# A fused attention and MLP block: the first level of the triangular inverse made one sequence ahead, and the down products regrouped

## The chip, the cores and the metric

The kernel runs on one core of a Trainium2 chip. The metric is the time of the whole program on the device in microseconds (us), as the median of several runs.

## The reference, cut to what matters

There are 32 sequences of 512 tokens with 256 channels, all in float32. For each sequence:

```python
x  = x + attn(layernorm(x))       # attn: a delta block and an MLP, each with its own layernorm
x  = x + ffn(layernorm(x))        # ffn: gate and up (256 -> 768), silu(gate) * up, down (768 -> 256)

def delta(x, ...):
    q, k, v = split(x @ gates_w + gates_b)
    k = k / norm(k)
    A = tril(k @ k.T, -1) + eye(T)
    u = solve_triangular(A, v, lower=True)
    y = (q @ k.T) @ (lr * u)
    return y @ out_w + out_b
```

The triangular system of 512 rows is solved in blocks of 128 tokens. Each diagonal block of 128 is inverted from the inverses of its four blocks of 32, in three levels.

## The kernel before, in words

A first part (to 255 us) makes the Gram matrices of all sequences and stores them in DRAM. The main part, to which the change belongs, runs over the 32 sequences, `i` = 0 to 31. Each engine has a body (`pe_body` L1248, `act_body` L1473, `dve_body` L1734, `pool_body` L1869), called once for each `i` (`overlapped`, L996), in which the order of the work is written out by hand. A body does three things interleaved: the attention of sequence `i` (`att`, `i` below 32), the MLP and the FFN's gate and up of sequence `i - 1` (`mlp`, from `i` = 1), and the FFN's down products of sequence `i - 2` (`down`, from `i` = 2). "Sequence `i`" below means the body of that `i`. Engines wait for each other by semaphores alone; `after` waits only from a certain `i` on.

The parts around the change:

- **Inverse of the diagonal blocks.** The inverses of the 32x32 blocks come from DRAM, as they are in `xinv` and transposed in `xT32`: four DMAs each (`load_inv`, L1941), signalled by `inv_in`. The first level (`pe_level`, L1023) multiplies `xT32` with the diagonal of the Gram matrix in `gg`: four matmuls of 96 columns in fp32, which the profile shows as eight commands "L1026". VectorE masks the result into `p1` (`masked`, L1582). Then come three row blocks: `pe_row_block` (L1037) multiplies `p1` and `xinv` (`f` = 1, 2, 3), and `row_block` on VectorE copies the result back into `xinv` (L1592), on which the next row block waits.
- **Block solve.** For block `j` = 3, 2, 1, 0: `pe_zstep` (L1048) makes z from `wt` and `xinv`; ScalarE copies it as `z_hi` (L1426), VectorE makes `z_lo` (L1647); `pe_wstep` multiplies z with the Gram blocks `gl_hi`, `gl_lo`; `pe_bt` multiplies it with `xhm_hi`, `xhm_lo`. `pe_bt` waits for `xhm_lo` before block 3. fp32 values are split into a high and a low fp32r part, and three products are made of each pair (L184).
- **xh, xhm, gl.** ScalarE normalizes `xt` into `xh` (four copies, L1498, order 3, 0, 1, 2), makes `xhm_hi` of the whole (L1528) and `gl_hi` of the Gram blocks (L1510). GpSimd makes the low parts `gl_lo` (L1902) and `xhm_lo` (L1908).
- **Transposes** of the MLP's input (t2) and of the FFN's input x3 (t3), both L1020, in fp32.
- **Down products** (`pe_down`, L1137, matmuls L1144): for each of four token blocks `j`, six hidden blocks `h`, each with a high (`hh`) and a low part (`hl`). `hl` of `h` = 0 to 3 is made by GpSimd at the end of the body before (L1933), `hl` of 4 and 5 by GpSimd at the begin (L1886).
- **Gate and up** (`pe_gate_up`, L1129), six hidden blocks at the end of a body.
- **Inverses of 32x32 blocks for later sequences.** VectorE inverts 128 of them, those of eight sequences, in 64 small steps (`invert_step`) and a copy, ten steps for each sequence (`dve_invert`, L1687): position `r` = `i` mod 8 within the group. At `r` = 0 GpSimd clears the buffer (L193), and step 1 scales it (L208).

The order on TensorE in a body with all three parts: level 1; down of `j` = 0, `h` = 0 to 3 (8 matmuls); row block 1; t2 transposes; row block 2; down of `j` = 1, `h` = 0 to 3 (8) and of `j` = 0, 1, `h` = 4, 5 (8); first half of the MLP's first product; row block 3; second half; z 3; down of `j` = 2; w 2; and so on to z 0; t3 transposes; bt 1 and 0; gate and up with the attention's remaining products between them.

SyncE issues the DMAs for the next sequence `n` (`load_blocks`, L1945): `xT32` once `pT_ps` tells that the level of `n - 1` is made, the diagonal, `gg` once `gl_lo` of `n - 1` is made, and `xinv` once z 0 is made.

Of the kernel before, what the change touches and what calls it, by code (L numbers as in the profile page):

```python
# [36 lines left out]
SUB = 32  # L37
# [11 lines left out]
def delta_block_kernel(nc, x, dn_g, dn_b, gates_w, gates_b, lr_w, lr_b, out_w, out_b, mn_g, mn_b,  # L49
# [31 lines left out]
    with ExitStack() as ctx:  # L81
# [847 lines left out]
        with ExitStack() as mc:  # L929
# [85 lines left out]
            with nc.Block() as block:  # L1015
# [232 lines left out]
                def pe_body(pe, i, att, mlp, down, m, r):  # L1248
# [8 lines left out]
                    if att:  # L1257
                        if i == 0:
                            pe.wait_ge(first_in, 16 * FIRST)
                        wait(pe, inv_in, i * 32 * QPB)  # L1260
                        wait(pe, gg_in, i * 16)
                        after(pe, a0_ev[1], i)
                        pe_level(pe, A0, diag, xT32, SUB, REST, slice(0, REST), pT_ps)
                        pe_weights(pe, i, 0)
                        if i == 0:
                            keep_busy(pe, S0, 2)
                    if down:
                        after(pe, sg_ev[HB - 1], i - 1)
                        after(pe, a0_ev[TB - 1], i)
                        pe_down(pe, i, 0, range(HB - 2 if att else HB - 1))  # L1270
                    if att and down:
                        pe_row_block(pe, i, 1)
# [23 lines left out]
                    if att and down:  # L1296
                        pe_row_block(pe, i, 2)
                        pe_down(pe, i, 1, range(HB - 2))
# [57 lines left out]
                    if mlp:  # L1356
# [4 lines left out]
                        pe_transposes(pe, (FO0, FO1), xn, t3_ps)  # L1361
                    if att:
# [6 lines left out]
                    if att:  # L1369
                        pe.wait_ge(bt_ev, i + 1)  # L1370
                        pe.wait_ge(factor_done, 1)
                        pe_square(pe, A0, bt2, wvo2, e_ps)
# [99 lines left out]

                def act_body(act, i, att, mlp, down, m, r):  # L1473
                    if i == 1:
                        act.wait_ge(wt_ps, FFN_STEPS)
                    if mlp:
# [14 lines left out]
                    if att:  # L1491
# [5 lines left out]
                        for j in (3, 0, 1, 2):  # L1497
                            act.activation(xh[:, j, :], xt[:, j, :], ACT.Identity, scale=rs[:, i % 2, 0, j:j + 1],  # L1498
                                           bias=rs[:, i % 2, 1, j:j + 1]).then_inc(xhm_done, 1)
                            if j == 3:  # L1500
# [4 lines left out]
                                if i == 0:  # L1505
                                    act.wait_ge(first_in, 16 * FIRST)
                                wait(act, gg_in, i * 16)
                                after(act, w_ps[0], i)
                                after(act, gl_lo, i)
                                act.activation(gl2[0][:, :], gg[:, 0:OFF], ACT.Copy).then_inc(gl_hi, 1)  # L1510
                    if mlp:
                        act_relu(act, i, 0, h12[0], h1_hi)
                        act_relu(act, i, 0, h1, h1_ev)
                        if i == 1:
                            act_z(act, i, 3)
                        act_relu(act, i, 1, h12[0], h1_hi)
                    act_weights(act, i, range(0, 4))
# [7 lines left out]
                    if att:  # L1525
                        act.wait_ge(xhm_done, TB * (i + 1))
                        after(act, bt_ps, i)
                        act.activation(xhm2[0][:, :, :], xh[:, :, :], ACT.Copy).then_inc(xhm_hi, 1)  # L1528
# [205 lines left out]
                def dve_body(dve, i, att, mlp, down, m, r):  # L1734
                    if att and not down:
                        masked(dve, i)
                        row_block(dve, i, 1)
                    if att and down:
                        masked(dve, i)
                    if mlp:  # L1740
                        dve.wait_ge(l2[2], i)
                        for k in range(CB):
                            after(dve, t3_ps[k], i - 1)
                        dve.tensor_scalar(xn[:, 1, :], a0[:, 1, :], mv2[:, 1, 0:1], sc2[:, 0, 1:2],
                                          ALU.subtract, ALU.mult).then_inc(xh2_first, 1)
                    if att:
# [8 lines left out]
                    if att:  # L1755
# [4 lines left out]
                        if i > 0:  # L1760
                            row_block(dve, i, 3)
                    if mlp:
                        dve_h1_lo(dve, i, 0)
                    if att:
# [44 lines left out]
                    dve_invert(dve, m, r, 1, 3)  # L1809
# [3 lines left out]
                    dve_invert(dve, m, r, 3, 4)  # L1813
                    if mlp:
                        dve_up(dve, i, 0)
                    dve_invert(dve, m, r, 4, 6)
                    if att:
                        dve_rest(dve, e2[1][:, :, :], bank3(A0), e2[0][:, :, :], e_hi, i + 1, e_ev)
                    dve_invert(dve, m, r, 6, 7)
                    if mlp:  # L1820
                        dve_up(dve, i, 1)
                    dve_invert(dve, m, r, 7, 8)
# [209 lines left out]
```

## Time and profile before

| | us |
|---|---|
| median of 3 runs | 1541.28 (1541.07 to 1541.4) |
| the profiled execution's own time | 1543.39 |
| its span, first to last instruction | 1541.7 |
| TensorE (PE) busy | 1524.6, 99% |
| VectorE (DVE) busy | 1096.0, 71% |
| ScalarE (ACT) busy | 876.1, 57% |
| GpSimd (POOL) busy | 827.8, 54% |

The rows of the section below come from the profile of one execution. Times are in us from the begin of the span. PE is TensorE's matmuls; L1144 is line 1144 of the kernel. A timeline row reads: start, duration, engine, line, operation, what it writes <- what it reads, shape, count; and in brackets the idle time of the engine before it and what ended that. Matmuls are pipelined: a duration of 0.28 us does not mean that the next one starts 0.28 us later, so their cost is read from start to start.

### The profile page before, as it was taken

What the parts mean: (1) busy time and instruction counts of PE and PEld (TensorE: products, weight loads), DVE (VectorE), ACT (ScalarE), POOL (GpSimd) and SP (SyncE); (2) the same over time, 40 slices, a digit from 0 to 9 for tenths busy, and PEclk for the clock granted to TensorE, in tenths of its full rate; (3) what the DMA queues carried; (4) which work ended last, traced back from release to release, by engine and by line L of the source; (5) the groups of instructions that cost most, each with busy time, mean ns of one, the idle gap of its engine ahead of it and who ended that gap; (6) DMA issues with size and microseconds to landing.
All of it is one profiled execution on the core that took longest, in us unless ns stands there. A gap on an engine that the chain in (4) does not pass through costs nothing.

```text
span 1541.7 us, 30678 instructions
## 1 busy us (share of the span) xinstructions
PE 1524.6 (99%) x10808; PEld 1358.8 (88%) x10808; DVE 1096.0 (71%) x2989; ACT 876.1 (57%) x1728; POOL 827.8 (54%) x947
## 2 busy tenths in 40 slices
PE   8999999899999999999999999999999999999998
PEld 7999998788888888888888888888888888888887
DVE  7777784577777767777777677777776666666665
ACT  6887775355555555555555555555555555555554
POOL 5457872255555555555555555555555555555542
PEclk9999999999999999999999999999999999999999
DMA  7999997212222322222222222222222222222210
GB/s 246 337 339 330 332 330 244 62 63 76 77 76 76 116 77 76 76 73 68 73 75 102 90 76 77 76 76 76 76 80 99 75 72 70 71 70 70 69 50 28
DMA packets 150170, 178.25 MB, mean 116 GB/s; under 512 B 78850, under 2 KB 132098, under 8 KB 141826
## 3 DMA queue, kind: packets, MB, share of 16 engines
q1 hardware_dynamic: 150018, 176.28, 34.6%
q8 instruction: 88, 1.44, 0.4%
q14 instruction: 64, 0.52, 0.1%
HBM read 98.64 MB, written 77.59 MB: 114 GB/s over the span
## 4 chain that ended last, share of the span: by engine, by line
PE 94%; DVE 2%; ACT 1%; issue 1%; DMA 1%; POOL 0%; SPq 0%; DVEq 0%; ACTq 0%; POOLq 0%
PE ps L184 46%; PE ps L1129 23%; PE ps L1144 12%; PE ps L1048 4%; PE ps L1020 4%; PE ps L677 2%; PE ps L1037 2%; PE ps L1026 1%; PE ps L701 1%; DMA xt<-in_L_attn_x_dram 0%; PE ps L1175 0%; DMA xk<-in_L_attn_x_dram 0%; DVE h_lo L1647 0%; DVE bst L487 0%; DVE xinv L1592 0%
## 5 line engine op out<-in xcount | busy, mean ns | idle before, releaser
L1933 POOL TENSOR_TENSOR hl<-late,hh 128x512 fp32r<-128x512 f32 x128 | 166.3, 1299 | 208.1 <-ACT hh L1416 208.1
L1411 ACT ACTIVATE late<-ps 128x512 f32<-128x512 f32 x192 | 114.5, 597 | 169.8 <-PE ps L1129 168.6
L1144 PE MATMUL ps<-wdT,hh 128*128 128x256 f32 x744 | 199.9, 304 | 0.0
L1642 DVE TENSOR_TENSOR late<-ps,late 128x512 f32<-128x512 f32 x192 | 132.8, 691 | 94.3 <-PE ps L1129 91.5
L1144 PE MATMUL ps<-wdT,hl 128*128 128x256 f32 x744 | 182.8, 281 | 0.3 <-DVE hl L1647 0.3
L1416 ACT ACTIVATE hh<-late 128x512 fp32r<-128x512 f32 x192 | 120.8, 629 | 109.3 <-DVE late L1642 109.3
L1867 POOL TENSOR_TENSOR sc<-ls,mhalf 128x4 f32<-128x4 f32 x63 | 64.8, 1028 | 215.9 <-DVE ls L1609 215.9
L1129 PE MATMUL ps<-xh3T_hi,wgT 128*128 128x512 f32 x382 | 152.4, 399 | 0.2 <-ACT late L1411 0.2
L1129 PE MATMUL ps<-xh3T_lo,wuT 128*128 128x512 f32 x382 | 151.5, 397 | 0.0
L1129 PE MATMUL ps<-xh3T_lo,wgT 128*128 128x512 f32 x382 | 151.3, 396 | 0.0
L1129 PE MATMUL ps<-xh3T_hi,wuT 128*128 128x512 f32 x382 | 150.7, 394 | 0.0
L1144 PEld LDWEIGHTS ps<-wdT,hh 128*128 128x128 f32 x744 | 140.5, 189 | 4.5 <-ACT late L1411 0.2
L1426 ACT ACTIVATE z_hi<-ps 128x256 fp32r<-128x256 f32 x128 | 48.9, 382 | 165.3 <-PE ps L1048 165.2
L1144 PEld LDWEIGHTS ps<-wdT,hl 128*128 128x128 f32 x744 | 140.6, 189 | 2.1 <-DVE hl L1647 0.5
L1592 DVE COPY xinv<-ps 32x64 f32<-32x64 f32 (+2 forms) x384 | 84.9, 221 | 71.4 <-PE ps L1037 66.5
L1908 POOL TENSOR_TENSOR xhm_lo<-xh,xhm_hi 128x1024 fp32r<-128x1024 f32 x32 | 76.6, 2394 | 84.1 <-ACT xhm_hi L1528 80.7
L184 PE MATMUL ps<-pT,xhTk 128*128 128x258 f32 (+2 forms) x768 | 118.3, 303 | 0.3 <-ACT scal L525 0.3
L184 PEld LDWEIGHTS ps<-pT,xhTk 128*128 128x128 f32 x768 | 106.8, 189 | 0.5 <-ACT scal L525 0.4
L1924 POOL TENSOR_TENSOR xa<-xt,b_bc 128x1024 f32<-128x1024 f32 x32 | 76.7, 2396 | 43.9 <-DVE work L1625 43.9
L184 PE MATMUL ps<-m_hi,xhT 128*128 128x256 f32 x512 | 96.0, 281 | 0.2 <-DVE m_lo L1647 0.2
L1129 PEld LDWEIGHTS ps<-xh3T_hi,wgT 128*128 128x128 f32 x382 | 71.7, 188 | 25.4 <-ACT late L1411 12.9
L1129 PEld LDWEIGHTS ps<-xh3T_lo,wuT 128*128 128x128 f32 x382 | 71.9, 188 | 18.1
(237 smaller groups left out, 4765.2 us busy)
## 6 DMA issues: line engine op xcount, KB each, us to landing
xhT_scratch<-xhTk SPq DMA_DIRECT2D x32, 1024.0 KB, 7.2
xhT<-xhT_scratch SPq DMA_DIRECT2D x32, 1024.0 KB, 6.3
gg_scratch<-late SPq DMA_DIRECT2D x32, 640.0 KB, 4.4
gg<-gg_scratch SPq DMA_DIRECT2D x32, 640.0 KB, 3.9
xk<-in_L_attn_x_dram SPq DMA_DIRECT2D x32, 512.0 KB, 5.7
xt<-in_L_attn_x_dram SPq DMA_DIRECT2D x32, 512.0 KB, 4.0
out_dram<-late SPq DMA_DIRECT2D x31, 512.0 KB, 2.9
low_scratch<-late SPq DMA_DIRECT2D x128, 16.0 KB, 3.5
```

Of the source, the lines that this page charges most:

```text
L184: mm = pe.matmul(dst, a[ka], b[kb], start=start, stop=(stop and n == 0), **kw)
L1020: mm = pe.transpose(ps[:, banks[k], blk(j)], src[:, j, blk(k)], ident[:, :])
L1129: mm = pe.matmul(ps[:, bank, :], w[:, k, blk(h)], part[:, k, :], start=(k == 0 and part is x3h), stop=(k == CB - 1 and part is x3l))
L1144: mm = pe.matmul(ps[:, bank, c0:c0 + C], part[:, h, blk(j)], wdT[:, h, :], start=(h == 0 and part is hh), stop=(h == HB - 1 and part is hl))
L1411: act.activation(sg[:, h % 2, :], ps[:, FG, :], ACT.Silu, scale=QUANT).then_inc(sg_ev[h], 1)
L1416: act.activation(hh[:, h, :], hf[:, h % 2, :], ACT.Copy).then_inc(hh_ev[h], 1)
L1592: op = dve.tensor_copy(xinv[rows, j, 0:f * SUB], ps[j * SUB:(j + 1) * SUB, row_bank(f), 0:f * SUB])
L1642: dve.tensor_tensor(hf[:, h % 2, :], ps[:, up_bank(h), :], sg[:, h % 2, :], ALU.mult).then_inc(hf_ev[h], 1)
L1867: pool.tensor_tensor(sc[:, 0, :], ls[:, 0, :], mhalf4[:, :], ALU.pow).then_inc(done, 1)
L1908: pool.tensor_tensor(xhm2[1][:, :, :], xh[:, :, :], xhm2[0][:, :, :].bitcast(F32), ALU.subtract).then_inc(xhm_lo, 1)
L1924: pool.tensor_tensor(xa[:, :, :], xt[:, :, :], b2_bc[:, :].unsqueeze(1).broadcast_to([P, TB, C]), ALU.add).then_inc(xb_done, 1)
L1933: pool.tensor_tensor(hl[:, h, :], hf[:, h % 2, :], hh[:, h, :].bitcast(F32), ALU.subtract).then_inc(hl_ev[h], 1)
```

## The change

- **Level 1** of sequence `i + 1` is made in body `i`, behind the t3 transposes, and its masking on VectorE behind x3's low parts, ahead of `bt_lo`. Sequence 0's own level stays at its begin, so that body 0 makes two levels and body 31 none. The loads of `xT32` signal `first_in`, those of `xinv` alone `inv_in`.
- **Down products**: those of `j` = 0 and of `j` = 1, `h` = 0 to 3, stand together at the begin of the body (16), ahead of row block 1; behind row block 2 only `h` = 4, 5 (8) are left. `hl` of block 4 is made by VectorE instead of GpSimd.
- **ScalarE**: from `i` = 2 on only `xh` block 3 is made in the old place; block 2 goes between the copies of the MLP's hidden values, blocks 1 and 0 behind them, directly ahead of `xhm_hi`. In body 0 `xhm_hi` is made ahead of four weight copies. In body 1 `gl_hi` is made first of all and z 3 is copied ahead of the hidden values, on VectorE too.
- **Sequences 0, 8, 16** (`r` = 0): GpSimd clears the buffer behind `xhm_lo` instead of ahead of `gl_lo`, and VectorE's inversion steps 1 and 2 to 9 come later, step 1 behind the first `dve_up`.

The diff, with most of its unchanged lines cut and the indentation reduced:

```diff
@@ -1257,18 +1257,16 @@
...
         pe.wait_ge(first_in, 16 * FIRST)
-    wait(pe, inv_in, i * 32 * QPB)
-    wait(pe, gg_in, i * 16)
-    after(pe, a0_ev[1], i)
-    pe_level(pe, A0, diag, xT32, SUB, REST, slice(0, REST), pT_ps)
+        pe_level(pe, A0, diag, xT32, SUB, REST, slice(0, REST), pT_ps)
+    wait(pe, inv_in, i * 16 * QPB)
     pe_weights(pe, i, 0)
...
 if down:
+    after(pe, a0_ev[TB - 1], i)
+    pe_down(pe, i, 0, range(HB - 2))
     after(pe, sg_ev[HB - 1], i - 1)
-    after(pe, a0_ev[TB - 1], i)
-    pe_down(pe, i, 0, range(HB - 2 if att else HB - 1))
-if att and down:
+    pe_down(pe, i, 1, range(HB - 2))
     pe_row_block(pe, i, 1)
...
@@ -1295,7 +1293,6 @@
...
 pe_row_block(pe, i, 2)
-pe_down(pe, i, 1, range(HB - 2))
 for h in (HB - 2, HB - 1):
...
@@ -1359,6 +1356,10 @@
...
     pe_transposes(pe, (FO0, FO1), xn, t3_ps)
+if att and i + 1 < NS:
+    pe.wait_ge(first_in, 16 * (FIRST + QPB * (i + 1)))
+    pe.wait_ge(gg_in, 16 * (i + 1))
+    pe_level(pe, A0, diag, xT32, SUB, REST, slice(0, REST), pT_ps)
 if att:
...
@@ -1369,6 +1370,8 @@
...
 pe.wait_ge(factor_done, 1)
+if i + 1 < NS:
+    pe.wait_ge(pT_ev, i + 2)
 pe_square(pe, A0, bt2, wvo2, e_ps)
...
@@ -1470,9 +1473,27 @@
...
 
+def act_gl(act, i):
+    if i == 0:
+        act.wait_ge(first_in, 16 * FIRST)
+    wait(act, gg_in, i * 16)
+    after(act, w_ps[0], i)
+    after(act, gl_lo, i)
+    act.activation(gl2[0][:, :], gg[:, 0:OFF], ACT.Copy).then_inc(gl_hi, 1)
+
+def act_xh(act, i, j):
+    act.activation(xh[:, j, :], xt[:, j, :], ACT.Identity, scale=rs[:, i % 2, 0, j:j + 1],
+                   bias=rs[:, i % 2, 1, j:j + 1]).then_inc(xhm_done, 1)
+
+def act_xhm(act, i):
+    act.wait_ge(xhm_done, TB * (i + 1))
+    after(act, bt_ps, i)
+    act.activation(xhm2[0][:, :, :], xh[:, :, :], ACT.Copy).then_inc(xhm_hi, 1)
+
 def act_body(act, i, att, mlp, down, m, r):
...
         act.wait_ge(wt_ps, FFN_STEPS)
+        act_gl(act, i)
     if mlp:
...
@@ -1494,7 +1515,7 @@
...
 
-for j in (3, 0, 1, 2):
+for j in (3, 0, 1, 2) if i < 2 else (3,):
     act.activation(xh[:, j, :], xt[:, j, :], ACT.Identity, scale=rs[:, i % 2, 0, j:j + 1],
...
@@ -1502,18 +1523,18 @@
...
                            bias=zero4[:, 0:1]).then_inc(w_ev[3], 1)
-            if i == 0:
-                act.wait_ge(first_in, 16 * FIRST)
-            wait(act, gg_in, i * 16)
-            after(act, w_ps[0], i)
-            after(act, gl_lo, i)
-            act.activation(gl2[0][:, :], gg[:, 0:OFF], ACT.Copy).then_inc(gl_hi, 1)
-if mlp:
+            if i != 1:
+                act_gl(act, i)
+if mlp:
+    if i == 1:
+        act_z(act, i, 3)
     act_relu(act, i, 0, h12[0], h1_hi)
     act_relu(act, i, 0, h1, h1_ev)
-    if i == 1:
-        act_z(act, i, 3)
+    if i >= 2:
+        act_xh(act, i, 2)
     act_relu(act, i, 1, h12[0], h1_hi)
+if i == 0:
+    act_xhm(act, i)
 act_weights(act, i, range(0, 4))
...
@@ -1523,9 +1544,11 @@
...
 if att:
-    act.wait_ge(xhm_done, TB * (i + 1))
-    after(act, bt_ps, i)
-    act.activation(xhm2[0][:, :, :], xh[:, :, :], ACT.Copy).then_inc(xhm_hi, 1)
+    if i >= 2:
+        act_xh(act, i, 1)
+        act_xh(act, i, 0)
+    if i > 0:
+        act_xhm(act, i)
     act_z(act, i, 2)
...
@@ -1732,17 +1755,18 @@
...
 def dve_body(dve, i, att, mlp, down, m, r):
+    if i == 0:
+        masked(dve, i)
     if att and not down:
-        masked(dve, i)
         row_block(dve, i, 1)
-    if att and down:
-        masked(dve, i)
     if mlp:
...
                           ALU.subtract, ALU.mult).then_inc(xh2_first, 1)
+    if att and down:
+        dve_hl(dve, i - 1, HB - 2)
     if att:
...
@@ -1759,9 +1783,11 @@
...
         row_block(dve, i, 3)
+if i == 1:
+    dve_z(dve, i, 3)
 if mlp:
     dve_h1_lo(dve, i, 0)
-if att:
+if att and i != 1:
     dve_z(dve, i, 3)
...
@@ -1806,20 +1832,27 @@
...
     dve_lo(dve, x3l, x3h, (FO0, FO1), x3h_ev, x3l_ev, i)
-dve_invert(dve, m, r, 1, 3)
+if att and i + 1 < NS:
+    masked(dve, i + 1)
+if r != 0:
+    dve_invert(dve, m, r, 1, 3)
 if att:
...
     dve_factors(dve, i, wqk2[1][:, :, :], wqk2[0][:, :, :], 2)
-dve_invert(dve, m, r, 3, 4)
+if r != 0:
+    dve_invert(dve, m, r, 3, 4)
 if mlp:
     dve_up(dve, i, 0)
-dve_invert(dve, m, r, 4, 6)
+if r != 0:
+    dve_invert(dve, m, r, 4, 6)
+else:
+    dve_invert(dve, m, r, 1, 2)
 if att:
     dve_rest(dve, e2[1][:, :, :], bank3(A0), e2[0][:, :, :], e_hi, i + 1, e_ev)
-dve_invert(dve, m, r, 6, 7)
+dve_invert(dve, m, r, 6 if r != 0 else 2, 7 if r != 0 else 4)
 if mlp:
     dve_up(dve, i, 1)
-dve_invert(dve, m, r, 7, 8)
+dve_invert(dve, m, r, 7 if r != 0 else 4, 8 if r != 0 else 5)
 if att:
...
@@ -1828,10 +1861,10 @@
...
     dve_rest(dve, m22[1][:, :, :], m2[:, :, :], m22[0][:, :, :], m2_hi, i + 1, m2_ev)
-dve_invert(dve, m, r, 8, 9)
+dve_invert(dve, m, r, 8 if r != 0 else 5, 9 if r != 0 else 7)
 if mlp:
     dve_up(dve, i, 3)
-dve_invert(dve, m, r, 9, INV_EACH)
+dve_invert(dve, m, r, 9 if r != 0 else 7, INV_EACH)
 if att:
...
@@ -1881,7 +1914,7 @@
...
 pool.wait_ge(xh2_first, i)
-for h in (HB - 2, HB - 1):
+for h in (HB - 1,):
     pool.wait_ge(hh_ev[h], i - 1)
...
@@ -1894,9 +1927,6 @@
...
     pool.tensor_tensor(xa2[:, :, :], xa[:, :, :], a0[:, :, :], ALU.add).then_inc(xa_done, 1)
-if r == 0:
-    wait(pool, inv_out, 32 * m)
-    invert_start(pool, lanes, m)
 if att:
...
@@ -1907,6 +1937,9 @@
...
                        ALU.subtract).then_inc(xhm_lo, 1)
+if r == 0:
+    wait(pool, inv_out, 32 * m)
+    invert_start(pool, lanes, m)
 if mlp and not att:
...
@@ -1938,15 +1971,15 @@
...
 
-def load_inv(sp, n, dst, src):
+def load_inv(sp, n, dst, src, done):
     for a in range(QPB):
-        sp.dma_start(dst[a * SUB:(a + 1) * SUB, :, a * SUB:(a + 1) * SUB], src[n][a]).then_inc(inv_in, 16)
+        sp.dma_start(dst[a * SUB:(a + 1) * SUB, :, a * SUB:(a + 1) * SUB], src[n][a]).then_inc(done, 16)
 
...
     wait(sp, inv_out, 32 * (n // GROUP))
-    load_inv(sp, n, xT32, invT_v)
+    load_inv(sp, n, xT32, invT_v, first_in)
     if n > 1:
...
@@ -1954,7 +1987,7 @@
...
 sp.wait_ge(z_ps[0], n)
-load_inv(sp, n, xinv, inv_v)
+load_inv(sp, n, xinv, inv_v, inv_in)
 
...
```

## Rows read from the trace of the kernel before

**Rows 1.** The page: TensorE's busy time (part 1) and the chain that ended last.

```profile
PE 1524.6 (99%) x10808; PEld 1358.8 (88%) x10808; DVE 1096.0 (71%) x2989; ACT 876.1 (57%) x1728; POOL 827.8 (54%) x947
...
PE 94%; DVE 2%; ACT 1%; issue 1%; DMA 1%; POOL 0%; SPq 0%; DVEq 0%; ACTq 0%; POOLq 0%
```

**Rows 2.** Timeline of TensorE: the first level of sequences 1, 2, 8, 9, 31.

```profile
285.50 0.84 PE L1026 MATMUL ps<-xT,gg 128*96 128x96 f32 x8
...
329.56 0.75 PE L1026 MATMUL ps<-xT,gg 128*96 128x96 f32 x7
...
564.19 0.75 PE L1026 MATMUL ps<-xT,gg 128*96 128x96 f32 x7
...
604.12 0.75 PE L1026 MATMUL ps<-xT,gg 128*96 128x96 f32 x7
...
1464.49 0.75 PE L1026 MATMUL ps<-xT,gg 128*96 128x96 f32 x7
```

**Rows 3.** Waits from 400 to 1500 us: total us, times, longest; TensorE's own.

```profile
PE ps L184 <- DVE bt_lo L1647: 0.5, 2, 0.3
...
PE ps L184 <- DVE z_lo L1647: 0.4, 2, 0.2
```

**Rows 4.** Timeline of TensorE, sequence 20: level 1 and the first down products.

```profile
1073.96 0.84 PE L1026 MATMUL ps<-xT,gg 128*96 128x96 f32 x8
1074.59 0.36 PE L1144 MATMUL ps<-wdT,hh 128*128 128x256 f32 x1
1074.79 0.28 PE L1144 MATMUL ps<-wdT,hl 128*128 128x256 f32 x1
1074.91 0.29 PE L1144 MATMUL ps<-wdT,hh 128*128 128x256 f32 x1
```

**Rows 5.** Timeline of ScalarE: three xh (sequence 20), the copies before xhm_hi (31).

```profile
1079.46 1.57 ACT L1498 ACTIVATE xh<-xt,rs 128x256 f32<-128x256 f32 x3
...
1473.24 0.69 ACT L1439 ACTIVATE h_hi<-ps,b1f 128x512 fp32r<-128x512 f32 x1 [0.53 <-PE ps L184]
...
1474.09 0.69 ACT L1439 ACTIVATE late<-ps,b1f 128x512 f32<-128x512 f32 x1
1474.66 1.07 ACT L1528 ACTIVATE xhm_hi<-xh 128x1024 fp32r<-128x1024 f32 x1
```

**Rows 6.** Timelines of GpSimd and TensorE: xhm_lo and its first product (31), the product (20).

```profile
1475.86 2.40 POOL L1908 TENSOR_TENSOR xhm_lo<-xh,xhm_hi 128x1024 fp32r<-128x1024 f32 x1 [2.59 <-ACT xhm_hi L1528]
...
1479.33 0.28 PE L184 MATMUL ps<-z_hi,xhm_hi 128*128 128x256 f32 x1
...
1088.76 0.28 PE L184 MATMUL ps<-z_hi,xhm_hi 128*128 128x256 f32 x1
```

**Rows 7.** Timelines of GpSimd and TensorE, sequence 0: xhm_lo and the product behind it.

```profile
264.85 2.37 POOL L1908 TENSOR_TENSOR xhm_lo<-xh,xhm_hi 128x1024 fp32r<-128x1024 f32 x1 [5.21 <-ACT xhm_hi L1528]
...
267.37 0.35 PE L184 MATMUL ps<-z_hi,xhm_hi 128*128 128x256 f32 x1 [0.64 <-POOL xhm_lo L1908]
```

**Rows 8.** Timeline of VectorE, sequence 20: masked, row block 1's copies, a low part.

```profile
1074.84 0.55 DVE L1584 TENSOR_TENSOR p<-ps,upper 96x384 f32<-96x384 f32 x1
...
1076.13 0.79 DVE L1592 COPY xinv<-ps 32x32 f32<-32x32 f32 x4 [0.41 <-PE ps L1037]
...
1084.28 0.69 DVE L1647 TENSOR_TENSOR h_lo<-late,h_hi 128x512 fp32r<-128x512 f32 x1 [0.15 <-ACT late L1439]
```

**Rows 9.** Timeline of VectorE, sequence 8: the low part of h and the scaling.

```profile
572.55 1.88 DVE L1647 TENSOR_TENSOR h_lo<-late,h_hi 128x512 fp32r<-128x512 f32 x1
...
586.85 1.22 DVE L208 TENSOR_TENSOR low<-low,inv 128x1024 f32<-128x1024 f32 x1
```

**Rows 10.** Timeline of TensorE, sequence 1: the first product of w step 2.

```profile
298.68 0.39 PE L184 MATMUL ps<-z_hi,gl_hi 128*128 128x256 f32 x1 [1.56 <-DVE z_lo L1647]
```

**Rows 11.** Stretches: length, busy us and commands of each engine; then PEclk, the granted clock.

```profile
268.00:272.00 4.00, 3.95 (x30) 3.57 (x29) 1.17 (x3) 0.98 (x2) 3.18 (x6) 1.00 0.00 0
...
300.00:303.00 3.00, 3.00 (x14) 2.82 (x13) 0.87 (x2) 0.33 (x1) 2.33 (x1) 0.50 0.04 15
```

## The prediction, made before the changed kernel ran

> **What bounds the kernel now.** I read the page's busy shares and the chain that ended last first: TensorE (PE) is busy 99% of the span and makes up 94% of the chain [rows 1]. So only what PE issues, or waits for, moves the time. Then I cut the span into sequences by the start of the first level, the first product of each [rows 2]. Sequence 1 takes 329.56 - 285.50 = 44.06 us, sequence 8 takes 604.12 - 564.19 = 39.93 us. From sequence 9 to 30 there are 22 starts to 1464.49: 860.37 us, less 0.86 for sequence 16, which has the length of 8, gives 39.07 us each. From 400 to 1500 us the view of the waits has only two of PE itself, bt_lo and z_lo, and both came twice [rows 3], in 8 and 16; so the 39.07 us of the others are PE's own work. What can be won lies in the disturbed sequences: 44.06 in sequence 1, and 39.93 - 39.07 = 0.86 us each in 8 and 16. What can be lost lies in the others: whatever is ready 0.5 us too late there is paid 30 times.
>
> **The change, part by part.**
>
> *The first level, moved.* In front of the down products it takes from 1073.96 to the second down product at 1074.79, 0.83 us; the third follows 0.12 after the second, as each would, so the level costs 0.71 us. Of these, 0.20 - 0.12 = 0.08 is the first fp32r product's delay behind an fp32 one, from 1074.59 to 1074.79 [rows 4]. At the new place the level follows fp32 transposes and precedes fp32r products too. I take 0.71 there as well, net 0. Bounds: 0.08 less in each sequence, since transposes and level now share one such delay (-2.4 us over 30); 0.08 more, if fp32 work of another shape pays for the change of its weights (+2.4). The value between is taken because the level's own part of the price, its eight products, goes along whole. Over the run one level goes from 31 (-0.7) and one is added in 0, where there were none to hide it. The down products keep their number and both are fp32r runs: 16 + 8 in place of 8 + 16, net 0. No DMA is added: the four loads of xT32 only signal another semaphore, and SyncE's queue finds pT_ps given earlier, so that they start earlier; none lands later than now. The second wait for them is nothing.
>
> *What the move does to the other engines.* PE now reaches everything between the down products and x3's transposes 0.71 us earlier, counted from the start of the sequence. A buffer that had more than that in hand hides it. The narrowest with a changed making is xhm_lo, which the product of block 3 with xhm needs. In sequence 31 the chain is: ScalarE (ACT) makes h_hi as soon as PE has finished (it idled 0.53), the copy to late at 1474.09, xhm_hi from 1474.66 [rows 5]; GpSimd (POOL) makes xhm_lo from 1475.86 to 1478.26, and PE takes it at 1479.33, 1.07 later [rows 6]. All of it hangs on PE, so it moves 0.71 earlier with it; but the change puts two copies xh (blocks 1 and 0) between late and xhm_hi, from i = 2 on. Three of them back to back take 1.57 [rows 5]: 0.49 from one to the next, 0.60 the last, and xhm_hi waits for its end: 0.49 + 0.63 = 1.12 us. Where they stood they were hidden in ACT's idle time ahead of the first relu, which is also 0.71 shorter now. So xhm_lo is ready at 1478.26 + 1.12 - 0.71 = 1478.67. In sequence 0 PE did wait for it and started at 267.37, with xhm_lo's end at 264.85 + 2.37 = 267.22: 0.15 later [rows 7]. So PE can start at 1478.82, and arrives, the level being gone from ahead of it, at 1479.33 - 0.71 = 1478.62: **a wait of 0.20 us**. In sequence 20 PE arrives 1088.76 - 1073.96 = 14.80 after the start in place of 14.84, and the wait is 0.25 [rows 4, 6]. I take 0.22 for each of the 30 sequences 2 to 31: **+6.6 us**. Bounds: nothing, if ACT's commands close up more than the rows show, and 0.35.
>
> *hl of block 4 and masked.* VectorE (DVE) gets hl of block 4 (0.69) ahead of the first row block's copies and loses masked there (0.55) [rows 8]. The copies come 0.24 later (eight down products more, the level less) and had 0.41 idle before them: 0.41 + 0.55 + 0.24 - 0.69 = 0.5 us idle remain, which hides it. POOL is left with block 5's alone. masked moves behind x3's low parts, ahead of bt_lo; bt_lo needs bt_hi, which the level on PE has moved back by 0.71, so 0.55 is covered: net 0 both.
>
> *Sequences 8 and 16.* Each loses 0.86 us around the two waits, z_lo 0.2 and bt_lo 0.3 of pure idle time [rows 3]. DVE's h_lo stood 1.88 us ahead of z_lo (POOL's memset had pushed gl_lo beside it), and the scaling stood 1.22 us ahead of bt_lo [rows 9]. The change puts both behind the needed work. 2 x -0.86 = -1.7 us. Nothing becomes late there: the scaling has the space in front of e_lo, the memset the idle time of POOL, which is busy 54% of the span [rows 1].
>
> *Sequence 1.* PE waits 1.56 us for z_lo [rows 10], and in 300 to 303 us its granted clock is 0.50, the 1.2 GHz level: 1.5 us lost [rows 11]. z first and the gl copy early take that wait away; late for the token products are then the relus' low parts, which stand behind z. I give back 0.5 of the wait and the whole clock: -2.0. The level for sequence 2 adds 0.7, where the removed one was hidden by the wait for sequence 0's statistics: -1.3 us.
>
> *Sequence 0.* The wait for xhm_lo, 0.64 [rows 7], goes, but z_hi stands behind xhm_hi and four weight copies now: -0.5. The level +0.7, the scaling ahead of e_lo +0.1: +0.3 us.
>
> **The sum:** +6.6 - 1.7 - 1.3 + 0.3 - 0.7 = +3.2 us. The profiled execution took 1543.39 (span 1541.7), 2.1 over the median of the runs, 1541.28. I add the difference to the median: **1544.5 us**. What a measurement can tell here is 0.2%, 3.1 us, so this is just at the edge of slower.
>
> **Rivals.**
>
> *The xhm wait is not there* (below 0.1 us): the repairs alone remain, -3.4 us, 1537.9. It decides at 3.4 / 30 = 0.11 us of wait: below, the kernel is faster. For it: 0.2 us is a small remainder of large terms, and if relu's ready time is later than I think both arrive later together. Against it: each term is a row. This is the case on the other side.
>
> *The clock falls again in sequence 1*: the long wait is cut in pieces, not all gone, and idle time remains around the transposes of x2. Then 1.5 us come back: 1546.0. For it: it fell after the 1.56 us wait [rows 10, 11]; against it: after the wait of 0.64 us in sequence 0 [rows 7] the granted clock stayed at 1.00 [rows 11]. The Trainium skill ("TensorE: Matmul & The Clock Gate", Part 4: PE-mode transpose) says that transposes do not count as PE activity. By that rule the stretch between the waits would look idler than it is and this rival would be the likelier; no row here tears the two apart.
>
> *The first row block's copies become late* on DVE: hl runs longer than 0.69 + 0.5 = 1.2 us. h_lo, the same shape, took 1.88 in sequence 8 beside a POOL command [rows 9], and POOL makes xn's block 0 near that place. Price: each 0.1 us over is 3 us; with 0.1, 1547.5. Against it: by my placing xn ends before hl starts. The Trainium skill ("GPSIMD Engine Reference", Specifications) says why the two collide: DVE commands with two SBUF inputs share POOL's interfaces; the 1.88 against 0.69 agrees.
>
> *The moved level switches cheaper or dearer* than I took: -2.4 or +2.4 us, 1542.1 or 1546.9.
>
> **How the numbers follow.** Forecast (wait of 0.13 to 0.3, clock holds) 0.50; no xhm wait 0.20; the clock again 0.12; late copies 0.08; the switch 0.10. The bound of slower is 1544.4. Of the forecast's 0.50, half lies above: 0.26 slower, 0.24 same. No wait: 0.15 faster, 0.05 same. Clock and late copies: 0.20 slower in all but 0.02. The switch: 0.01 faster, 0.07 same, 0.02 slower. Sum: faster 0.16, same 0.38, slower 0.46. The range: 1537.5 leaves out little below the case without a wait; above, 1548.0 takes in a wait of 0.33 and the late copies' 0.1. I leave out some 0.15.
>
> **What would show it.** In the new profile: from sequence 9 on the starts of the down products are 39.3 us apart, and the first product with xhm idles with POOL's xhm_lo (L1908 now) as releaser: right. 39.07 or less: the forecast is wrong by that term. Sequence 8 as long as its neighbours: that repair right. Granted clock 1.00 around 300 us, sequence 1 near 42.8 us. An idle time before the second row block over its present one: the third rival.

## The result, and the profile after

The changed kernel takes 1544.87 us (median of 12 runs, 1544.65 to 1546.62); the kernel before took 1542.01 on the same chips (12 runs, 1540.84 to 1543.19). The ratio is 1.0022, with an interval of 1.0015 to 1.003: slower, by about what a measurement can tell. The 12 times of before form two groups of six, 1540.84 to 1541.49 and 1542.52 to 1543.19, which go with TensorE's granted clock (last section), and their median lies in the gap. The lower group has its middle at 1541.2. The changed kernel's times, without the two highest, have theirs at 1544.8. Compared so, the change costs 3.6 us. The profiled execution took 1544.70 with a span of 1542.4; that of before, 1543.39 with 1541.7.

The page of the kernel after, part 1 and the chain by engine; they answer to [rows 1].

```profile
PE 1523.8 (99%) x10808; PEld 1359.2 (88%) x10808; DVE 1124.3 (73%) x3019; ACT 882.9 (57%) x1728; POOL 797.1 (52%) x917
...
PE 81%; DVE 1%; ACT 1%; issue 0%; POOL 0%; DVEq 0%; ACTq 0%; POOLq 0%
```

TensorE is as busy as before; 30 instructions went from GpSimd to VectorE (hl of block 4). The chain's shares add up to 83% only, so it decides nothing here.

The sequences are cut as for [rows 2]; their first work is now a down product. Counted from the level's starts, the rows that stand above as "sequence 20" [rows 4, 5, 6, 8] are of sequence 21; no difference in them hangs on that. Timeline of TensorE after: the first down products of sequences 2, 8, 9 and 31.

```profile
328.63 0.28 PE L1144 MATMUL ps<-wdT,hh 128*128 128x256 f32 x1
...
564.00 0.28 PE L1144 MATMUL ps<-wdT,hh 128*128 128x256 f32 x1
564.12 0.29 PE L1144 MATMUL ps<-wdT,hl 128*128 128x256 f32 x1
...
603.18 0.28 PE L1144 MATMUL ps<-wdT,hh 128*128 128x256 f32 x1
...
1465.84 0.28 PE L1144 MATMUL ps<-wdT,hh 128*128 128x256 f32 x1
```

(1465.84 - 603.18) / 22 = 39.21 us, where it was 39.07 without the two waits. Sequence 8 takes 603.18 - 564.00 = 39.18, as its neighbours, in place of 39.93. So the change loses 0.14 us in nearly every sequence and wins 0.75 in two.

Where the 0.14 comes from is seen in sequence 24. Timelines of ScalarE, GpSimd and TensorE after, which answer to [rows 5, 6].

```profile
1200.45 0.69 ACT L1442 ACTIVATE late<-ps,b1f 128x512 f32<-128x512 f32 x1
1201.02 1.09 ACT L1485 ACTIVATE xh<-xt,rs 128x256 f32<-128x256 f32 x2
1202.15 1.06 ACT L1491 ACTIVATE xhm_hi<-xh 128x1024 fp32r<-128x1024 f32 x1
```

```profile
1203.35 2.40 POOL L1938 TENSOR_TENSOR xhm_lo<-xh,xhm_hi 128x1024 fp32r<-128x1024 f32 x1 [3.64 <-ACT xhm_hi L1491]
```

```profile
1205.41 0.28 PE L184 MATMUL ps<-z_lo,gl_hi 128*128 128x256 f32 x1
1205.53 0.28 PE L184 MATMUL ps<-z_hi,gl_lo 128*128 128x256 f32 x1
1205.90 0.36 PE L184 MATMUL ps<-z_hi,xhm_hi 128*128 128x256 f32 x1
1206.09 0.28 PE L184 MATMUL ps<-z_lo,xhm_hi 128*128 128x256 f32 x1
```

xhm_hi ends at 1203.21, GpSimd starts 0.14 later and ends at 1205.75, and TensorE's first product with xhm starts at 1205.90, 0.15 after that. The products ahead of it come every 0.12; this one comes after 0.37, so it waited 0.25. Note how little of this the views name. No bracket stands behind the row, and the view of waits from 400 to 1500 us lists no wait of TensorE at all, because idle time is counted from the modelled end (0.28 long) and not from when the next product could have started: 0.37 - 0.28 leaves 0.09, and no row here names an idle time under 0.15. A wait of TensorE under some 0.3 us must be read from start to start.

Two more places. Timeline of VectorE after, sequence 24, which answers to [rows 8]:

```profile
1192.69 0.89 DVE L1670 TENSOR_TENSOR hl<-late,hh 128x512 fp32r<-128x512 f32 x1
1193.97 0.18 DVE L1615 COPY xinv<-ps 32x32 f32<-32x32 f32 x1 [0.39 <-PE ps L1037]
```

And the stretch around the former fall of the clock (start and end, length, busy us of each engine, granted clock), before and after:

```profile
299.80:303.20 3.40, 3.40 (x15) 3.22 (x16) 1.17 (x4) 0.40 (x2) 2.37 (x1) 0.51 0.06 24
```

```profile
300.00:303.00 3.00, 3.00 (x26) 2.95 (x26) 2.03 (x6) 0.39 (x1) 2.31 (x1) 1.00 0.00 0
```

### The profile page after: what moved, and what is told of

The parts are those of the page before. It is cut to its first block, busy times and chain, and to the rows that moved or that the text cites. A ratio compares the mean times of both kernels' runs of the same rounds, so it can differ in the third digit from the quotient of the medians.

```text
span 1542.4 us, 30678 instructions
## 1 busy us (share of the span) xinstructions
PE 1523.8 (99%) x10808; PEld 1359.2 (88%) x10808; DVE 1124.3 (73%) x3019; ACT 882.9 (57%) x1728; POOL 797.1 (52%) x917
## 4 chain that ended last, share of the span: by engine, by line
PE 81%; DVE 1%; ACT 1%; issue 0%; POOL 0%; DVEq 0%; ACTq 0%; POOLq 0%
PE ps L184 35%; PE ps L1129 23%; PE ps L1144 12%; PE ps L1020 4%; PE ps L1048 4%; PE ps L1037 2%; PE ps L1026 1%; PE ps L1175 0%; PE ps L1161 0%; PE ps L1081 0%; POOL sc L1900 0%; PE ps L267 0%; DVE late L1665 0%; PE ps L1203 0%; DVE wt L1621 0%
```

## The experiments

The theory: the copies of xh ahead of xhm_hi make TensorE wait for xhm_lo in each of 30 sequences, and this is what the change costs. The rivals: the moved level, the regrouped products or the longer work of VectorE cost it. Lengths of sequences below are read from start to start of the attention's first product, as the mean of sequences 2 to 30; by this measure before has 39.14 (39.08 without 8 and 16) and after 39.21. The runs were taken on several chips, each with before beside it. The lower group of before has its middle at 1541.2 to 1541.9 us, depending on the chip, so times of two changed kernels are also compared by what each has over this group on its own chip.

**GpSimd makes xh block 0** (on the kernel after). The copy leaves ScalarE's queue ahead of xhm_hi and goes to GpSimd, behind the wait for the low part of the hidden values.

```diff
                             act_xh(act, i, 1)
-                            act_xh(act, i, 0)
...
+                    if att and i >= 2:
...
+                        pool.wait_ge(h1_lo[0], i)
+                        pool.tensor_scalar(xh[:, 0, :], xt[:, 0, :], rs[:, i % 2, 0, 0:1], rs[:, i % 2, 1, 0:1],
+                                           ALU.mult, ALU.add).then_inc(xhm_done, 1)
```

> The changed kernel, with the copy of xh block 0 (from i = 2) made by POOL behind the relus' first low part, where it idles, so that only one copy (block 1) stands ahead of xhm_hi. Theory 1 (the loss is PE's wait for xhm_lo): xhm_lo is ready 0.49 us earlier, the wait goes in all 30 sequences; PE's interval before the first xhm product falls from 0.36-0.39 to 0.12 us. Since the wait for wt at z 1 (0.11 us), hidden now, comes back, a sequence gets 0.15 us shorter, 39.03, in all -4.5 us: 1540.4. Theory 2 (the level costs more at its new place than at its old one): the wait goes too, but the sequence is not below 39.07, and the kernel does not come under the one before. Against both: POOL's copy collides with VectorE's low parts, then z_lo and w 2 come late and nothing is won.

1539.61 us (11 runs), against 1542.04 of before: ratio 0.998, interval 0.9971 to 0.9989. **It beats both kernels**: 2.4 us under before, 5.3 under the change by the medians, and 6.0 by what each has over the lower group of before on its own chips. Its sequences take 39.01 us, 0.205 less than after. Timelines of GpSimd and TensorE, this kernel, sequence 24:

```profile
1195.73 0.56 POOL L1939 TENSOR_SCALAR xh<-xt,rs 128x256 f32<-128x256 f32 x1 [0.75 <-DVE h_lo L1669]
1198.13 2.39 POOL L1945 TENSOR_TENSOR xhm_lo<-xh,xhm_hi 128x1024 fp32r<-128x1024 f32 x1 [1.84 <-ACT xhm_hi L1491]
```

```profile
1200.81 0.28 PE L184 MATMUL ps<-z_hi,gl_lo 128*128 128x256 f32 x1
1200.92 0.28 PE L184 MATMUL ps<-z_hi,xhm_hi 128*128 128x256 f32 x1
```

xhm_lo ends at 1200.52, and the product comes 0.11 after the one before it: no wait. The copy, 0.56 long, lies in GpSimd's idle time.

**One copy more** (on the kernel after): the dose doubled, with a copy that nobody reads.

```diff
+                            act.activation(xn2[:, 0, :], xt[:, 1, :], ACT.Identity, scale=rs[:, i % 2, 0, 1:2],
+                                           bias=rs[:, i % 2, 1, 1:2])
                             act_xh(act, i, 1)
                             act_xh(act, i, 0)
```

> The changed kernel with one 128x256 copy more on ScalarE directly ahead of xh block 1's (its result is not used). Theory 1: the wait for xhm_lo grows by 0.49 us in full, as nothing is left to absorb it: a sequence takes 39.67, +14.7 us over the changed kernel, 1559.5. Rival (the wait has slack that the trace does not show): less.

1558.42 us, ratio 1.0111 (1.0097 to 1.0125), 39.68 us a sequence, 0.46 more than after. Timeline of TensorE, this kernel:

```profile
1215.47 0.28 PE L184 MATMUL ps<-z_hi,gl_lo 128*128 128x256 f32 x1
1216.30 0.36 PE L184 MATMUL ps<-z_hi,xhm_hi 128*128 128x256 f32 x1 [0.55 <-POOL xhm_lo L1941]
```

0.83 from one to the next where it was 0.37: what ScalarE gets later by 0.49 [rows 5], TensorE loses. The wait is long enough now to be named, with the releaser that the theory has.

**Only the copies moved** (on the kernel before): level, products and VectorE's order stay.

```diff
-for j in (3, 0, 1, 2):
+for j in (3, 0, 1, 2) if i < 2 else (3,):
...
+                        if i >= 2:
+                            act_xh(act, i, 2)
                         act_relu(act, i, 1, h12[0], h1_hi)
...
+                        if i >= 2:
+                            act_xh(act, i, 1)
+                            act_xh(act, i, 0)
                         act.wait_ge(xhm_done, TB * (i + 1))
```

> The kernel before with the copies of xh moved as in the change and nothing else; the level stays where it was. Theory 1, sharpened: xhm_hi hangs on PE's m1 product as the xhm product does, so where the level stands does not change the margin; the two copies ahead of xhm_hi alone do. Before, xhm_lo ends 1.07 us ahead of the product, 0.145 are signalling, the copies take 1.12: PE waits 0.2 us, z 1's 0.11 us for wt is absorbed, a sequence takes 39.15 to 39.25, +3 to +5 us: 1545 to 1547. Rival (the prediction's words, taken narrowly: the level's 0.71 us uses up the margin): 39.07, same time.

1547.66 us (5 runs), ratio 1.0036 (1.0023 to 1.0048), a little over the 1547 expected, and 39.23 us a sequence without 8 and 16, where the kernel after has 39.22. Of the 6.4 us over before, 4.2 are 30 x 0.14. The profiled execution, which is the median, has the fall of the clock too, 1.6 us (last section); three of the five runs stand at 1547.7, the others at 1546.1 and 1546.9. Some 0.6 us are left over. Timeline of TensorE, this kernel:

```profile
1208.93 0.28 PE L184 MATMUL ps<-z_hi,gl_lo 128*128 128x256 f32 x1
1209.30 0.36 PE L184 MATMUL ps<-z_hi,xhm_hi 128*128 128x256 f32 x1
```

The same 0.37. So the copies alone make the wait, and the place of the level has no part in it.

**Why did the copies have to move?** Three runs answer. *Down products 8 and 16 again* (on the kernel after):

```diff
                         after(pe, sg_ev[HB - 1], i - 1)
-                        pe_down(pe, i, 1, range(HB - 2))
                         pe_row_block(pe, i, 1)
...
                         pe_row_block(pe, i, 2)
+                        pe_down(pe, i, 1, range(HB - 2))
```

> The changed kernel with the down products as before: 8 ahead of row block 1 and 16 behind row block 2. The level is gone from ahead of them, so the transposes of x2 are reached 0.95 us earlier than in the changed kernel, at 1.3 us after the start of the sequence, while ScalarE ends xn at 1.8: PE waits 0.6 us for it in each sequence, +18 us, 1562. If the regrouping is of no use: 1545.

1565.37 us, ratio 1.015 (1.0134 to 1.0165), 39.90 a sequence; 3.4 us more than expected. With the level gone from the begin and only eight products there, TensorE reaches the t2 transposes before their input is made. Waits of TensorE in this kernel, 400 to 1500 us (total, times, longest):

```profile
PE ps L1020 <- POOL work L1913: 18.7, 27, 1.0
```

*The copies back in the old place* (on the kernel after, the diff below), and *only the regrouped products* (on the kernel before, the reverse of the diff just shown):

```diff
-for j in (3, 0, 1, 2) if i < 2 else (3,):
+for j in (3, 0, 1, 2):
...
-                        if i >= 2:
-                            act_xh(act, i, 2)
...
-                        if i >= 2:
-                            act_xh(act, i, 1)
-                            act_xh(act, i, 0)
```

> The changed kernel with all copies of xh in their old place, ahead of the first relu, for every i. Theory 1: the wait for xhm_lo is gone, but the relus start 1.0 us later, z_hi of block 3 0.3 us later, and PE waits some 0.2 us for z_lo at w 2 instead; a sequence takes 39.1 to 39.25, the kernel is within 2 us of the changed one. Theory 2: the same waits do not matter; the sequence keeps 39.18.

> The kernel before with the sixteen down products at the begin and nothing else. The number of changes between fp32 and fp32r stays, and nothing waits: a sequence keeps 39.07 us, same time (within 1 us). If the down products in one run of 16 are what made e1's sequence 38.99 instead of 39.07, it falls to 38.99 here too, -2.2 us. And of the 0.55 us that the changed kernel's executions take more than their span than before's do (2.3 against 1.75): either it is here or not.

1550.37 us, ratio 1.0053 (1.0041 to 1.0066), and 1549.3 us, ratio 1.0051 (1.0038 to 1.0063): 39.30 and 39.38 us a sequence. Both are misses. The second was expected to take the time of before. The first was expected within 2 us of the kernel after and is 5.5 over it: its sequences account for 2.5; in four of its five runs the mean granted clock is under 1.000 (in the profiled one 0.83 over the first 20 us, with the first product of the attention 4.35 us later than after), and the fifth took 1548.11. Both wait at a place that the theory did not name. Timelines of ScalarE and TensorE in the kernel with the regrouped products alone:

```profile
1202.84 1.57 ACT L1498 ACTIVATE xh<-xt,rs 128x256 f32<-128x256 f32 x3
1204.31 0.67 ACT L1439 ACTIVATE h_hi<-ps,b1f 128x512 fp32r<-128x512 f32 x1
1204.88 0.67 ACT L1439 ACTIVATE late<-ps,b1f 128x512 f32<-128x512 f32 x1
```

```profile
1204.94 0.59 PE L1048 MATMUL ps<-wt,xinv 128*128 128x256 f32 x2
1205.61 0.39 PE L1144 MATMUL ps<-wdT,hh 128*128 128x256 f32 x1
```

The down products of `j` = 2 write the bank that late (the relu) reads last; it ends at 1205.55, and they start at 1205.61, 0.67 after z 3, where the kernel after needs 0.24 (the rows at 1199.40 and 1199.64 there). With the copies back in the old place it is 0.67 too (1205.62 to 1206.29). With only 8 down products between the transposes and the MLP's product, the relus behind three copies of xh come too late. So each part of the change calls for the next: the level leaves the begin, so 16 products stand there; so the relus are short of time, and the copies go behind them; so xhm_lo is late.

**Sequences 8 and 16 alone, and sequence 1 alone** (each on the kernel before; the diff is the change's own, for `r` and for `i == 1`).

```diff
-                    if r == 0:
-                        wait(pool, inv_out, 32 * m)
-                        invert_start(pool, lanes, m)
...
-dve_invert(dve, m, r, 1, 3)
+if r != 0:
+    dve_invert(dve, m, r, 1, 3)
```

> The kernel before with nothing but the repair of sequences 8 and 16 (POOL's clearing behind xhm_lo, the inversion steps 1 to 9 later at r = 0). Both theories: sequences 8 and 16 take 39.07 instead of 39.93, -1.7 us against the kernel before; if the repair needs the other parts of the change, less.

1540.36 us (11 runs) against 1542.04, ratio 0.9989 (0.998 to 0.9998): -1.7 us, as expected. Sequences 8 and 16 take 39.01, as their neighbours.

```diff
+                        act_gl(act, i)
...
+                    if i == 1:
+                        act_z(act, i, 3)
                     act_relu(act, i, 0, h12[0], h1_hi)
                     act_relu(act, i, 0, h1, h1_ev)
-                    if i == 1:
-                        act_z(act, i, 3)
```

> The kernel before with the repair of sequence 1 alone (gl_hi first, z 3 ahead of the relus). The prediction gave this 2.0 us, 1.5 of it from the clock. But the profiled execution of before lay 1.7 us above most runs, with a mean clock of 0.999. Theory A (the clock falls only in some executions, and the median has none of it): the median gains 0.4 us or less. Theory B: the median gains 2 us.

1541.05 us (11 runs) against 1541.21, ratio 0.9999 (0.999 to 1.0008): nothing that the medians can tell, though sequence 1 is 2 us shorter between the two profiled executions. Timelines of TensorE, the attention's first product in sequences 0 and 1, of before and of this kernel:

```profile
282.56 0.39 PE L184 MATMUL ps<-m_hi,xhT 128*128 128x256 f32 x1 [0.17 <-DVE m_lo L1647]
...
322.98 0.28 PE L184 MATMUL ps<-m_hi,xhT 128*128 128x256 f32 x1
```

```profile
282.59 0.39 PE L184 MATMUL ps<-m_hi,xhT 128*128 128x256 f32 x1 [0.16 <-DVE m_lo L1652]
...
321.00 0.28 PE L184 MATMUL ps<-m_hi,xhT 128*128 128x256 f32 x1
```

40.42 against 38.41 us. But the kernel of the run before, which leaves sequence 1 alone, needed 38.84 in its profile, in which the clock did not fall there. So the repair wins 0.43 us, and the other 1.6 are the fall of the clock, which about half of the executions of before have (last section). The runs say the same: the lower groups of the two kernels lie 0.5 apart (1540.7 and 1541.2).

**hl of block 4 back on GpSimd**, alone and with xh block 0 on GpSimd too (both on the kernel after). They ask for the part outside the span, which is 1.7 us in the profiled execution of before and 2.3 in that of after.

```diff
-                        dve_hl(dve, i - 1, HB - 2)
...
-                        for h in (HB - 1,):
+                        for h in (HB - 2, HB - 1):
```

> The changed kernel with hl of block 4 made by POOL again, as before. Theory 1: hl of block 5 is ready some 0.2 us ahead of its product, POOL's later work has time, the wait for xhm_lo is unchanged: a sequence takes 39.18, same span as the changed kernel. If POOL is late with it, PE waits in front of the last four down products, and the sequence is longer by that. The open question beside it: executions of kernels with the change's DVE and POOL split take 2.3 us more than their span, those of before 1.75. If the 30 instructions moved to VectorE make the 0.5, this one returns to 1.75 and its time is 0.5 below the changed kernel's; if not, 2.3 stays.

> e1 (xh block 0 on POOL) with hl of block 4 on POOL too. Theory 1: sequence 38.99 as in e1, unless POOL's chain (two hl, xa2, gl_lo, xh block 0) is now late: gl_lo ends some 0.3 us later, then w 2 waits or not. Time 1539.6 or 0.3 less, if the time outside the span falls to 1.75.

1545.18 us, ratio 1.0018 (1.0009 to 1.0027), and 1540.19, ratio 0.9986 (0.9977 to 0.9995). Both ratios flatter: 14 of the 21 runs of before beside them had the fall of the clock. Over its lower group (1541.5) they are +3.6 and -1.3, where after has +3.6 and the kernel with block 0 on GpSimd -2.4. So hl's place makes no difference in the first, and costs about 1 us in the second. The part outside the span is 1.75 in both, as before. The sequences take 39.22 and 39.08, against 39.21 and 39.01 with hl on VectorE. The copy on GpSimd wins 5 to 6 us with hl in either place.

## Why the prediction was right, and where it was not

1544.87 came where 1544.5 was forecast, in the case that was called the likeliest and for the reason given. The sum is better than its terms: two of them were off by nearly 2, in opposite directions. That they cancel is luck. "Measured" below is change against before in the two profiled executions, without the 1.6 us that the fall of the clock cost before's: span +2.3, and +0.55 outside it.

| step | forecast | measured | from |
|---|---|---|---|
| wait for xhm_lo, 30 sequences | +6.6 | +6.1 | after against block 0 on GpSimd, 0.205 each |
| level and regrouped products | 0 (-2.4 to +2.4) | -1.9 | 39.01 without the wait against 39.08, in 29 |
| sequences 8, 16 | -1.7 | -1.7 | that part alone |
| sequence 1 | -1.3 | +0.4 | 39.21 against 38.84 |
| sequence 0 | +0.3 | 0.0 | from its level to the attention's first product, 27.57 against 27.56 |
| sequence 31, no level | -0.7 | -0.8 | 38.28 without the wait against 39.07 |
| ahead of sequence 0 | not named | +0.3 | its level starts at 255.26 against 255.00 |
| outside the span | not named | +0.55 | the runs' times less their spans |
| sum | +3.2 | +2.95 | medians: +2.86; without falls of the clock: +3.6 |

*The wait for xhm_lo.* Right in place, mechanism and size. Each link of the chain is where the step put it: from h_hi's start to xhm_hi's start it was 1.42 us in sequence 31 [rows 5] and is now 2.55 (1473.88 to 1476.43), 1.13 more, with 1.12 forecast. The level's 0.71 stands on both sides of that step's sum and cancels; the kernel with only the copies moved has the same wait. The product comes 0.15 behind xhm_lo's end, as in sequence 0 [rows 7]. The sign that the prediction named, an idle time with xhm_lo as releaser, did not appear, since no view names so short a wait. One thing was missed. Segments of sequence 25, from start to start, in us, worked out from the starts of the products in the trace:

```
                          before    after    block 0 on GpSimd
6 products z with gl       0.717    0.969    0.717
6 products z with xhm      0.738    0.785    0.736
z 1 (2 commands)           0.349    0.242    0.349
transposes t3 (8)          0.792    0.874    0.873
down products (24)         3.130    3.034    3.008
```

The wait costs 0.25 ahead of the first product and 0.05 behind it (the row at 1205.90 is 0.19 ahead of the next), and 0.11 comes back at z 1: 0.19 in these segments, 0.205 in whole sequences, the rest in pieces that no run explains. At z 1 TensorE had waited for wt before. The kernel before, timelines of VectorE and TensorE in sequence 21:

```profile
1088.96 0.48 DVE L1598 SCALAR_TENSOR_TENSOR wt<-xh,rs,ps 128x256 f32<-128x256 f32 x1 [0.23 <-PE ps L184]
```

```profile
1089.49 0.70 PE L1048 MATMUL ps<-wt,xinv 128*128 128x256 f32 x2
1089.84 0.47 PE L1144 MATMUL ps<-wdT,hh 128*128 128x256 f32 x1
```

wt ends at 1089.44 and z 1 starts at 1089.49. The wait shows only as 0.35 to the next product in place of 0.24. "The 39.07 us of the others are PE's own work" was thus wrong by 0.11: a wait put in 0.8 us ahead of one that was there already takes its place in part.

*The rival without a wait* is out: the wait is 0.25, twice its deciding 0.11. *The late copies* are out: hl took 0.89 and the idle time behind it is still 0.39. The collision that this rival feared is there: hl took 0.88 to 0.89 in 23 of 30 sequences (here beside GpSimd's copy of xn, 1192.33 to 1193.05), and 0.67 to 0.69 in the others, as the shape takes alone. In three of these GpSimd's copy ran beside it too and was itself the longer one, 1.1 to 1.2 in place of 0.72. That agrees with what the Trainium skill ("GPSIMD Engine Reference", Specifications) says of commands of VectorE with two inputs in SBUF sharing GpSimd's interfaces, though 0.2 us is all that it cost hl here.

*The level.* In itself it costs nothing more or less than before, as taken: the down products lose the 0.08 behind fp32 work [rows 4] (564.00 to 564.12 now) and t3's transposes gain 0.08. What makes it -1.9 is some 0.065 a sequence in pieces under 0.03 (the rest of the down products, z 3's and z 2's neighbours, gate and up), which no run explains. It lies within the bounds given.

*Sequence 1* is the step that failed. "I give back 0.5 of the wait and the whole clock: -2.0" is right for the profiled execution: the part alone took 40.42 to 38.41, and with the level's 0.8 the kernel after has 39.21. It is wrong for the forecast, since that was added to the median of three runs, 1541.28, all of the lower group, and the profiled execution stood 2.1 above this median. That was in the text, and was used only to shift the sum. A gain of 1.5 us read from a stretch of the profiled execution cannot be taken from runs that do not have it. The rival "the clock falls again" did not come in the profile (1.00 from 300 to 303); two of the 12 runs of after stand 1.7 us above the rest, with a mean granted clock under 1.000, so it may in some.

*Sequence 0* came out 0.3 below its forecast. The first product of the attention is at 282.84 in place of 282.56, but that difference is there before the part begins, and the kernels with this same sequence 0 whose clock did not fall ahead of it start its level anywhere from 254.98 to 255.31.

*Outside the span*, 0.55 us, was not thought of. It goes with the 30 instructions of hl: with them back on GpSimd it is 1.75 again. The times show no gain from that (+3.6 over the lower group of before in both), and why is open.

The measured terms add up to +2.95, and the profiled pair gives +2.9 directly. The medians give +2.86, but that of before lies between its two groups; without falls of the clock the runs give +3.6. The 0.7 between is not explained; the lower groups of before differ by as much from chip to chip. So the forecast's 1544.5 is closer to 1544.87 than the terms deserve. The gain from taking the wait away, 5.3 us by medians, 6.0 without falls of the clock and 6.3 by the two profiled executions, bounds the largest term from outside: 0.17 to 0.21 a sequence.

## What to carry to other kernels

When work is taken out from ahead of a bound engine, everything after it is due earlier; moving another engine's copies to fit the first due time can miss the second, so follow each moved copy to every buffer behind it in its queue, and look for an engine with idle time to take it (here 0.56 us on GpSimd, worth 5 to 6 us). Read short waits of TensorE from start to start, and ask whether a wait in front of another one only takes its place. Before a stretch of the profiled execution is counted as a gain, compare this execution's time with the median: what it has over the median may be just that stretch. And look at the single times: a median that falls between two groups moves with their shares and not with the kernel.

## What the runs showed of the hardware that was not expected

**The granted clock falls in some executions and not in others of one kernel, and not always in one place.** The times of before fall into two groups with nothing between: of 21 runs on one chip, 13 took 1541.37 to 1542.14 and 8 took 1543.16 to 1543.63; of 15 on another, 5 were in the upper group, of 21 on a third, 14, and of the 12 beside the changed kernel, 6. That is 33 of 69. The upper group's mean granted clock is 0.999 and the lower's 1.000. The profiled execution of before is of the upper group and has 0.51 from 299.8 to 303.2, the 1.2 GHz level; 3.4 us at half the clock are 1.7 us, about the distance of the groups (1.4 to 1.6). TensorE had waited 1.56 us shortly before [rows 10]. But the profiled execution with only sequences 8 and 16 mended, where that wait is too, is also of its kernel's upper group (span 1540.3, most others 1538.4 to 1538.7), and its clock fell in the first 20 us. Two stretches of it:

```profile
0.00:20.00 20.00, 16.09 (x106) 13.74 (x106) 12.11 (x52) 8.40 (x20) 10.28 (x36) 0.91 0.55 173
```

```profile
299.80:303.20 3.40, 2.84 (x20) 2.60 (x21) 2.06 (x6) 1.76 (x4) 1.56 (x1) 1.00 0.47 160
```

(Its work is 1.7 us behind in the second, so this stretch begins a little earlier in the sequence.) So the long wait was neither needed nor enough, and to mend it alone does not cure the falls: with sequence 1 mended, 5 of 11 runs are in the upper group. With the whole change they are rarer: a mean granted clock under 1.000 came in 2 of 12 runs of after, 1 of 11 with block 0 on GpSimd, 1 of 11 with hl there and 0 of 11 with both. What decides it stays open.

**The time outside the span is not fixed**: 1.75 us in before and the kernels built on it, 2.25 to 2.3 in after, 2.07 with one copy fewer on ScalarE and one more on GpSimd, and 1.75 again with hl of block 4 on GpSimd. Its cause was not found.

**From one engine to the next**: in the kernel after GpSimd started 0.14 us after ScalarE's xhm_hi ended and TensorE 0.14 to 0.15 after GpSimd's xhm_lo, in all 30 sequences; TensorE started 0.05 after VectorE's wt in the rows of before, and 0.06 after ScalarE's relu in those with the regrouped products alone.
